# Statistics of the attention output: four chunks summed on VectorE ahead of one product with ones

**Profile.** One profiled execution on the slowest core, in us unless ns is written; L12 is line 12 of the kernel. 1 busy time (PEld: TensorE's weight loads), 2 busy tenths in 40 slices (PEclk: granted clock), 3 DMA queues, 4 the chain that ended last, 5 costly groups with the idle time before them and its releaser, 6 DMA issues.

```text
span 2153.1 us, 28998 instructions; the slowest of 8 cores (2145.2 to 2153.1 us)
## 1 busy us (share of the span) xinstructions
PE 2114.0 (98%) x9728; PEld 951.7 (44%) x9728; DVE 1345.4 (62%) x2127; ACT 687.1 (32%) x1080; POOL 179.7 (8%) x344
## 2 busy tenths in 40 slices
PE   6999999999999999999999999999999999999999
PEld 2444444444444444444444444444444444444444
DVE  4768866743332017752888888888888885444442
ACT  3355357664445435431223323223333100000000
POOL 2000000000000100111000000000000000000000
PEclk8999999999999999999999999999999999999999
DMA  9844434444444573789865644444444756555552
GB/s 155 218 69 70 79 70 78 70 78 70 77 73 75 91 125 50 120 134 147 191 126 93 147 90 90 87 79 87 90 79 81 162 108 130 112 114 117 118 117 60
DMA packets 61600, 222.18 MB, mean 103 GB/s; under 512 B 6416, under 2 KB 6544, under 8 KB 60432
## 3 DMA queue, kind: packets, MB, share of 16 engines
q0 software_dynamic: 48960, 178.28, 48.4%
q1 hardware_dynamic: 12496, 42.05, 6.0%
HBM read 377.59 MB, written 20.97 MB: 185 GB/s over the span
## 4 chain that ended last, share of the span: by engine, by line
PE 89%; DVE 5%; DMA 3%; issue 1%; ACT 1%; POOL 0%; DVEq 0%; ACTq 0%; POOLq 0%
PE ps L332 39%; PE ps L628 28%; PE ps L641 18%; DMA xcv<-wv 1%; DMA xcv<-w 1%; PE ps L579 1%; DVE rc L720 1%; DMA wring<-w 1%; DVE xcv L723 0%; PE ps L494 0%; PE ps L491 0%; PE ps L451 0%; PE ps L469 0%; PE ps L374 0%; DVE rc L993 0%
## 5 line engine op out<-in xcount | busy, mean ns | idle before, releaser
L332 PE MATMUL ps<-lnx,wring 128*128 128x512 bf16 x1536 | 343.1, 379 | 0.0
L332 PE MATMUL ps<-xcv,wring 128*128 128x512 bf16 x1152 | 253.7, 379 | 1.0 <-DVE xcv L723 0.8
L332 PEld LDWEIGHTS ps<-lnx,wring 128*128 128x128 bf16 x1536 | 150.3, 98 | 181.3
L332 PE MATMUL ps<-att,wring 128*128 128x512 bf16 x1024 | 229.7, 379 | 0.0
L641 PE MATMUL ps<-x_sb,wring 128*128 128x512 bf16 x960 | 217.4, 379 | 0.0
L628 PE MATMUL ps<-xcv,wring 128*128 128x512 bf16 x864 | 204.1, 379 | 1.9 <-ACT sc L1340 1.9
L1383 POOL DMA_DIRECT2D wring<-w x208 | 109.7, 530 | 1143.3 <-PE ps L628 607.9
L628 PE MATMUL ps<-lnx,wring 128*128 128x512 bf16 x864 | 204.1, 379 | 0.0
L628 PE MATMUL ps<-xcv,lnx 128*128 128x512 bf16 x864 | 204.1, 379 | 0.0
L332 PEld LDWEIGHTS ps<-xcv,wring 128*128 128x128 bf16 x1152 | 112.2, 98 | 136.6 <-issue 1.8
L332 PEld LDWEIGHTS ps<-att,wring 128*128 128x128 bf16 x1024 | 100.1, 98 | 120.5
(11 more groups left out here) (195 smaller groups left out, 2505.2 us busy)
## 6 DMA issues: line engine op xcount, KB each, us to landing
wring<-w POOLq DMA_DIRECT2D x208, 512.0 KB, 6.4
wring<-wk POOLq DMA_DIRECT2D x28, 512.0 KB, 5.9
wring<-wv POOLq DMA_DIRECT2D x28, 512.0 KB, 6.0
x_sb<-x SPq DMA_DIRECT2D x2, 4096.0 KB, 25.6
wring<-wq POOLq DMA_DIRECT2D x16, 512.0 KB, 5.9
wring<-wg POOLq DMA_DIRECT2D x16, 512.0 KB, 6.0
wring<-wo POOLq DMA_DIRECT2D x16, 512.0 KB, 6.7
res<-x_sb SPq DMA_DIRECT2D x8, 1024.0 KB, 29.4
```

The costliest lines, as they stand in the source:

```text
L332: mm = E.matmul(bank(bk), wv[:, c * 128:(c + 1) * 128], rhs(c), start=(c == 0), stop=(c == NCH - 1), skip_group_check=True)
```

**Timings so far.**

| | us |
|---|---|
| time, median of 2 (2153.91 to 2154.45) | 2154.18 |
| the profiled execution: its time | 2154.61 |
| its span on the slowest core | 2153.1 |
| TensorE (PE) busy | 2114.0 (98%) |
| VectorE (DVE) busy | 1345.4 (62%) |
| ScalarE (ACT) busy | 687.1 (32%) |

**Computes.**

```python
def attn(x, ...):                       # x is already layer-normed
    ...                                 # q, k, v, gate, a scan over k*v
    out = (mem * q).reshape(b, t, c)
    y = jnp.einsum('btc,dc->btd', out, Wo)
    mu = jnp.mean(y, axis=-1, keepdims=True)
    var = jnp.mean(jnp.square(y - mu), axis=-1, keepdims=True)
    return (y - mu) * lax.rsqrt(var + LN_EPS) * ln_w + ln_b

x = x + attn(_layernorm(x), ...)
x = x + ffn(_layernorm(x), W1, W2, W3)  # silu(x W1) * (x W3), Hadamard, W2
```

**Modification.** In each half the first twelve groups are taken in three sets of four. ScalarE squares the four chunks of a set into four separate tiles. VectorE adds the four chunks pairwise and then the two sums (`ysums`: two additions of 1,024 elements per partition, two of 512), one tile for y and one for its square, and TensorE does one product with ones for each (`yquad`), in group 16s+4q+5. Groups 12 to 15 of each half go on as before (`ystat`). In half 0 VectorE does its three sets ahead of `rows(4)`; in half 1 it does them after `y_pair(0, 1)`, after `y_pair(0, 5)` and after `apply(4, 1)`.

```diff
--- before.py
+++ after.py
@@ -33,7 +33,7 @@
 atap cv csilu
 mk mv mq mg mnk mnq msqk mvc mlnk mrnk msqq mlnq mrnq mg1 mg2 mg3 alnb
 mkv mf2 mscan mqr matt mgt
-wo yb ysq pys ya yx xb xq pxs
+wo yb ysq yq pys ya yx xb xq pxs
 fg fl fh fsi fpr fhc bvh bfv
 tf ws sg sl gc gd gs lc ld lp hs hr0 hr1 hr2 hr3
 wvh w2t w2p xs xr0 xr1 xadd out0 out1
@@ -62,6 +62,17 @@
 QUAD = [1, 2, 3, 6, 4, 5, 7]
 SUM_USED = [1, 2, 6]
 XPAIR_WO = {17 + p: p for p in range(8)}
+YQ = 3
+YSINGLE = [12, 13, 14, 15, 28, 29, 30, 31]
+YQUAD_WO = {16 * s + 4 * q + 5: 3 * s + q for s in range(2) for q in range(3)}
+YQUAD_AT = {16 * s + 4 * q + n: 3 * s + q for s in range(2) for q in range(3) for n in range(4)}
+YSUM_AT = {1: 3, 5: 4}
+
+
+def ystats_upto(w):
+    return sum(1 for q in YQUAD_WO.values() if 4 * q + 3 + (4 if q >= YQ else 0) <= w) + sum(1 for v in YSINGLE if v <= w)
+
+
 XSTAT_WO = {18 + p: p for p in range(8)}
 XPAIR_F = {1: [0, 1], 2: [2], 3: [3, 4], 4: [5], 5: [6, 7]}
 XSTAT_F = {2: [0, 1], 3: [2], 4: [3, 4], 5: [5], 6: [6, 7]}
@@ -205,6 +216,11 @@
         gate = [rcb[:, 0:512], rcb[:, 512:1024]]
         qg = [rcb[:, 1024:1536], rcb[:, 1536:2048]]
         xrow = [rb, sc]
+        ysq4 = [[half(sk, 0), half(sk, 1), rcb[:, 0:512], rcb[:, 512:1024]], [tok(att, c, 0) for c in range(4)]]
+        yt = [rcb[:, 1024:1536], rcb[:, 1536:2048], tok(att, 4, 0), tok(att, 5, 0)]
+        yus = [[half(sv, 0), half(sv, 1)], [tok(att, 6, 0), tok(att, 7, 0)]]
+        ysqp = [(two(sk[:, :]), two(rcb[:, 0:1024])), (pair(att, 0, 0), pair(att, 1, 0))]
+        ytp = [two(rcb[:, 1024:2048]), pair(att, 2, 0)]
         ctmp = att[:, 14 * NTOK:16 * NTOK].bitcast(F32)
 
         def hid(c):
@@ -485,13 +501,22 @@
             def ystat(w):
                 d, s = WO_ORDER[w]
                 m, q = (6, 7) if s == 0 else (4, 5)
-                if w == 0:
-                    E.wait_ge(S["mlnq"], 2 * NCH)
                 E.wait_ge(S["yb"], w + 1)
                 E.matmul(bank(m), onesc[:, :], tok(lnx, d, s), start=(w % 16 == 0), stop=(w % 16 == 15),
                          skip_group_check=True)
                 E.wait_ge(S["ysq"], w + 1)
                 E.matmul(bank(q), onesc[:, :], half(sk, w % 2), start=(w % 16 == 0), stop=(w % 16 == 15),
+                         skip_group_check=True).then_inc(S["pys"], 1)
+
+            def yquad(n):
+                s = n // YQ
+                m, q = (6, 7) if s == 0 else (4, 5)
+                if n == 0:
+                    E.wait_ge(S["mlnq"], 2 * NCH)
+                E.wait_ge(S["yq"], 4 * n + 3)
+                E.matmul(bank(m), onesc[:, :], yus[s][0], start=(n % YQ == 0), stop=False, skip_group_check=True)
+                E.wait_ge(S["yq"], 4 * n + 4)
+                E.matmul(bank(q), onesc[:, :], yus[s][1], start=(n % YQ == 0), stop=False,
                          skip_group_check=True).then_inc(S["pys"], 1)
 
             def xstat(s, h):
@@ -520,7 +545,6 @@
                 d, s = WO_ORDER[w]
                 wait_w(E, LWO[d, s])
                 if w == 2:
-                    ystat(0)
                     E.wait_ge(S["mg1"], 2 * NCH)
                 if w >= 4:
                     E.wait_ge(S["yb"], w - 3)
@@ -528,7 +552,10 @@
                 if s:
                     E.wait_ge(S["mgt"], 2 * NCH)
                 part(YB[w % 4], wbuf(LWO[d, s]), lambda c: tok(att, c, s), 0, 12)
-                ystat(w - 1)
+                if w in YQUAD_WO:
+                    yquad(YQUAD_WO[w])
+                if w - 1 in YSINGLE:
+                    ystat(w - 1)
                 part(YB[w % 4], wbuf(LWO[d, s]), lambda c: tok(att, c, s), 12, 16).then_inc(S["wo"], 1)
                 if w in XSTAT_WO:
                     xstat(0, 2 * XSTAT_WO[w])
@@ -896,16 +923,39 @@
                     E.wait_ge(S["fh"], o - 1)
                 E.tensor_tensor(half(prod, o % 2), half(sil, o % 2), bank(2 + o % 2), ALU.mult).then_inc(S["fpr"], 1)
 
-            E.wait_ge(S["pys"], 16)
+            def ysums(n):
+                s, q = divmod(n, YQ)
+                w0 = 16 * s + 4 * q
+                p0 = WO_ORDER[w0][0] // 2
+                E.wait_ge(S["ysq"], w0 + 4)
+                E.wait_ge(S["yb"], w0 + 4)
+                if n:
+                    E.wait_ge(S["pys"], ystats_upto(w0 - 1))
+                    E.wait_ge(S["yq"], 4 * n)
+                E.tensor_tensor(ytp[s], pair(lnx, p0, s), pair(lnx, p0 + 1, s), ALU.add).then_inc(S["yq"], 1)
+                E.tensor_tensor(ysqp[s][0], ysqp[s][0], ysqp[s][1], ALU.add).then_inc(S["yq"], 1)
+                E.wait_ge(S["yq"], 4 * n + 1)
+                E.tensor_tensor(yus[s][0], yt[2 * s], yt[2 * s + 1], ALU.add).then_inc(S["yq"], 1)
+                E.wait_ge(S["yq"], 4 * n + 2)
+                E.tensor_tensor(yus[s][1], ysq4[s][0], ysq4[s][1], ALU.add).then_inc(S["yq"], 1)
+
+            E.wait_ge(S["mgt"], 2 * NCH)
+            for n in range(YQ):
+                ysums(n)
+            E.wait_ge(S["pys"], ystats_upto(15))
             rows(4, half(sc, 0), half(ra, 0), half(ra, 1), 6, 7)
             for p in range(8):
                 y_pair(0, p)
+                if p in YSUM_AT:
+                    ysums(YSUM_AT[p])
             E.wait_ge(S["pxs"], NCH)
             rows(5, half(sc, 0), half(rb, 0), half(rb, 1), 6, 7)
             E.wait_ge(S["yx"], NCH)
             for p in range(8):
                 apply(4, p, half(rb, 0), half(rb, 1))
-            E.wait_ge(S["pys"], 32)
+                if p == 1:
+                    ysums(5)
+            E.wait_ge(S["pys"], ystats_upto(31))
             rows(6, half(sc, 0), half(ra, 0), half(ra, 1), 4, 5)
             for p in range(8):
                 y_pair(1, p)
@@ -1250,11 +1300,23 @@
                 d, s = WO_ORDER[w]
                 E.wait_ge(S["wo"], w + 1)
                 E.copy(tok(lnx, d, s), bank([2, 3, 0, 1][w % 4])).then_inc(S["yb"], 1)
-                if w >= 2:
-                    E.wait_ge(S["pys"], w - 1)
+                if w in YQUAD_AT:
+                    n = YQUAD_AT[w]
+                    dst = ysq4[s][w % 4]
+                    if n == 0:
+                        E.wait_ge(S["mnq"], 2 * NCH)
+                        E.wait_ge(S["mgt"], 2 * NCH if w == 2 else 2 * NCH - 4)
+                    elif n == YQ:
+                        E.wait_ge(S["wo"], 16)
+                    else:
+                        E.wait_ge(S["yq"], 4 * n)
                 else:
-                    E.wait_ge(S["mnq"], 2 * NCH)
-                E.square(half(sk, w % 2), bank([2, 3, 0, 1][w % 4])).then_inc(S["ysq"], 1)
+                    dst = half(sk, w % 2)
+                    if w - 2 in YQUAD_AT:
+                        E.wait_ge(S["yq"], 4 * YQUAD_AT[w - 2] + 4)
+                    else:
+                        E.wait_ge(S["pys"], ystats_upto(w - 2))
+                E.square(dst, bank([2, 3, 0, 1][w % 4])).then_inc(S["ysq"], 1)
 
             def x_out(s, h):
                 n = NCH * s + h
@@ -1324,7 +1386,7 @@
                         E.wait_ge(S["lp"], 4 * k)
                     else:
                         E.wait_ge(S["pxs"], 2 * NCH)
-                        E.wait_ge(S["pys"], 2 * NCH)
+                        E.wait_ge(S["pys"], ystats_upto(31))
                 elif k:
                     E.wait_ge(S["gs"], 4 * k)
                 else:
```

**Predicted.** The prediction took TensorE to bound the kernel. From 2154.2 us it took off 4.5 for half 0 and added 8.2 for half 1, about 2158 us, 8 times in 10 between 2150 and 2163.

**Effect.** Change in run time: +0.32%.

The changed kernel took 2160.9 us against 2153.9 us before (medians): a ratio of 1.0032, 95% interval 1.0022 to 1.0042. It is about 7 us slower; 2158 us had been forecast, in a range of 2150 to 2163.

A forecast was written before the change was run, and what follows sets the result against it.

The forecast's parts named there:

- a larger loss in half 1: VectorE's chain over the pairs in half 1: about 12.3 us more, 4.1 absorbed, so about 8.2 us show.
- Half 0: Wo stage on TensorE, half 0: 18 fewer products at 0.216 us save 3.9 us, 4.5 with a short wait.
- a short wait that goes too: Half 0: the wait for the first chunk's copy goes, taking the 3.9 us gain to 4.5 us.
- The work of the sums: VectorE in half 1: three sets of sums at 2.2 us each add 6.6 us to its chain.
- The waits: VectorE in half 1: waits some 2.8 us for the square of chunk 19 behind pair 1, the same behind pair 5.
- The idle time that would absorb: VectorE's 7.41 us idle ahead of the second rows: some 3.3 stays, so 4.1 us absorb the added work and waits.
- the last pair's way through ScalarE and TensorE: Ahead of the second rows in half 1: some 3.3 us of VectorE's 7.41 us idle that stays.
- The sum: Whole kernel: 2154.2 - 4.5 + 8.2, about 2158 us; half 1's part of it is 8.2 us.

**Why the prediction was right, and where it was too small.**

The forecast was a small loss, 2154.2 - 4.5 + 8.2 = 2158 us: a gain in half 0, a larger loss in half 1. The kernel took 2160.9 us, 7 more than before.

**Main cause of the outcome.** While TensorE multiplies half 1, VectorE normalizes half 0 in pairs of chunks, in program order. The change put the additions of a set of four chunks between two pairs, at a point where the set's fourth chunk was not yet multiplied and squared. VectorE stood still 4.87 and 5.14 us there, and all pairs behind came late; TensorE, which needs each pair's result x in its own order, waited in turn. Half 1's stretch, from VectorE's first normalization rows to the second Hadamard product of the feed-forward stage, became 13.09 us longer. With the same additions put one pair later, so that they found their chunks, the waits were 0.70 us and none, that stretch was 11.42 us shorter than in the changed kernel, and the whole kernel was at 0.9993 of the time before (0.9984 to 1.0002) in place of 1.0032.

**Half 0: right.** The step was that 18 products less at 0.216 us (3.9 us) and a short wait that goes too make 4.5 us, since VectorE had nothing else to do. The stretch of half 0, from the first product with Wo to the first normalization rows, fell from 66.64 to 61.91 us, by 4.73, and with the change made in half 0 alone the kernel took 0.9974 of the time before (0.9963 to 0.9985).

**The work of the sums: small, as forecast.** The step was three sets at 2.2 us, some of it hidden in VectorE's idle time ahead of the second rows. A set took 1.9 us: its additions start some 0.6 and 0.34 us apart, and the forecast had added their durations, 0.685 and 0.425. With the additions alone, on data that was there, the stretch of half 1 grew by 2.50 us; the time, 1.0030 (0.9997 to 1.0062), doesn't contradict this and doesn't settle it.

**The waits: right in kind, too small in size.** The step was a wait of some 2.8 us ahead of each of two sets, 5.6 together; measured were 10.0. The term left out the clock. TensorE, waiting for x for 1.50, 3.36 and 3.36 us, came back to a granted clock of 0.50 (1.2 GHz) shortly after, and its next groups, among them the one whose square VectorE was waiting for, took longer: 5.14 us instead of 3.46 for the first set's last chunk. With the three gaps filled by products that nobody needs, the clock stayed at 1.00 (2.4 GHz), the two waits were 3.18 and 3.98 us, and half 1's stretch was 4.20 us shorter, at 8.89 us over before, against the forecast's 8.2. On one core of the changed kernel the clock stayed at 1.00 behind the first gap with nothing filled in, and VectorE's wait there was 3.19 us. So the clock's fall is the 4 us that the forecast lacked. The whole times of the filled and of the changed kernel (1.0022 and 1.0032) overlap in their intervals; this point rests on the traces, in which all eight cores of either agree.

**The idle time that would absorb: too large for the kernel as it was.** The step was that of 7.41 us of idle VectorE 3.3 would remain as the last pair's way through ScalarE and TensorE, and 4.1 would absorb. With the sets one pair later 3.21 us remained, close to the step; in the changed kernel 5.27, and 3.89 with TensorE's gaps filled, so part of that is the clock's price too.

**The sum: near at full clock, and in part by luck.** With the clock at 1.00 the waits were 7.2 us where the forecast had 5.6, the three sets 5.6 where it had 6.6, and the idle time absorbed 3.5 where it had 4.1. The errors have different signs, so the sum came nearer (8.89 against 8.2) than the waits. (Sets and waits make 12.2 us in the forecast's own numbers, not 12.3; that changes nothing.)

**What stays open.** The traces put the net loss at 8.4 us on the cores compared, the times at 7.0 with an interval of 4.7 to 9.0. Behind the stretches told here the program took 1260.9 to 1265.9 us on the eight cores before and 1260.4 to 1263.5 after, so a difference of 1.4 us can't be placed there. Why the second wait is 3.98 us at full clock, and not near the first's 3.18, was not tried.

**What to carry to other kernels.**

Before moving work from the bounding engine to one that looks idle, ask in which order that engine will meet it, and whether its inputs are there at that point: an operation that waited at the head of VectorE's program held up all behind it here, and that wait, 4.87 and 5.14 us, not the set's 1.9 us of work, was the price. Where two engines feed each other in a fixed order, count the way from one's result to the other's next need, and put the moved work behind the step that covers it; one pair later was enough. Add to a new wait of TensorE what its clock may cost after it; here that was 4.2 us.

**What the runs showed that was not expected.**

A wait of TensorE of only 1.50 us, followed by four statistics products with short gaps between them, could be followed by a fall of the granted clock from 1.00 to 0.50, on the slowest core when TensorE had begun its next group (the windows from 804 to 810 us). It was so on seven of eight cores in the changed kernel and on six of eight with the sets one pair later; on the other three, after the same wait, the clock stayed at 1.00, and what decides between them stays open. Before the change a wait of 1.08 us one group earlier was followed by no fall on any core. Together the falls in half 1 added 4.2 us to the 8.9 us that it lost without them.
